# Edge messages summed into nodes: finished banks copied one window later, the next bank cleared behind the products, the gather's wait set to VectorE's second product

### Which function is being tuned?

```python
es = ys[dst]; ev = yv[dst]                     # gathered rows, 256 numbers each
m0a = wA * es * sh0
m0b = wD * jnp.einsum('eud,ed->eu', ev, sh1) * INV_SQRT3
m1a = wB[:, :, None] * es[:, :, None] * sh1[:, None, :]
m1b = wC[:, :, None] * ev * sh0[:, :, None]
mid_s = jnp.concatenate([m0a, m0b], axis=1)
mid_v = jnp.concatenate([m1a, m1b], axis=1)
ns = jax.ops.segment_sum(mid_s, src, num_segments=N)
nv = jax.ops.segment_sum(mid_v, src, num_segments=N)
```

### What was edited?

The copies are renumbered in ScalarE's order: before the scalings of step s it now makes copy 2(s-1)-1 in place of 2(s-1), and after them copy 2(s-1) in place of 2(s-1)+1. TensorE clears a window's next bank behind the window's products, where it did so ahead of them; its wait for copies is looser by one ahead of the products and unchanged ahead of the clear. GpSimd's wait for VectorE's products is looser by one.

```diff
             def gather(it, k):
                 s = TP * it + k
                 pool.wait_ge(pay_ld[k], 32 * it + 32)
-                free(pool, prod, 3 * (s + 1 - TP))
+                free(pool, prod, 3 * (s + 1 - TP) - 1)
                 free(pool, dot_rdy, s + 1 - TP)
...
             def older(it, k):
+                s = TP * it + k
+                if not isinstance(s, int) or s:
+                    evict(2 * s - 1)
+
+            def newer(it, k):
                 evict(2 * (TP * it + k))
-
-            def newer(it, k):
-                evict(2 * (TP * it + k) + 1)
 
             act.wait_ge(cleared, 4)
             ring_steps(act, (older, 1), (dot, 0), (newer, 1))
+            evict(2 * NS - 1)
             evict(2 * NS)
...
-                    free(pe, evicted, w - 1)
-                    clear(e.ring[:, bass.ds(then, 512)])
+                    free(pe, evicted, w - 2)
                     if h == 0:
                         pe.wait_ge(hot_rdy, 2 * s + 2)
                         pe.wait_ge(msg_rdy, s + 1)
...
                     mm.then_inc(summed, 1)
+                    free(pe, evicted, w - 1)
+                    clear(e.ring[:, bass.ds(then, 512)])
```

### Where does the old version spend its time?

How to read it: one execution, slowest core, us unless ns; L and a number is a source line. 1 busy time by engine, 2 the same in 40 slices (tenths; PEclk the granted TensorE clock), 3 DMA queues, 4 the chain that set the end, 5 groups by cost and what they waited for, 6 DMA issues and landing times. The chain is left out here.

```text
span 5186.3 us, 105328 instructions
## 1 busy us (share of the span) xinstructions
PE 4215.1 (81%) x16426; PEld 2353.3 (45%) x16427; DVE 3757.5 (72%) x8164; ACT 3198.2 (62%) x10234; POOL 3409.4 (66%) x3493
## 2 busy tenths in 40 slices
PE   4888999788888888588888888888788888873898
PEld 3666555566666666222222222222222222263566
DVE  8666666788888888577777777777777777757223
ACT  5454333477777776377767777777677777674221
POOL 4777777777777777677777767777776777613500
PEclk9999999999999999799999999999999999995899
DMA  4444444444444443466666666666666666650000
GB/s 135 141 154 154 152 150 152 138 132 135 132 134 132 133 133 125 130 192 191 192 186 190 187 187 187 194 190 193 184 194 187 189 191 187 185 172 14 29 16 26
DMA packets 496921, 781.30 MB, mean 151 GB/s; under 512 B 165703, under 2 KB 269767, under 8 KB 496844
## 3 DMA queue, kind: packets, MB, share of 16 engines
q0 software_dynamic: 159744, 441.38, 25.9%
q1 hardware_dynamic: 337100, 339.03, 24.2%
HBM read 518.04 MB, written 262.02 MB: 150 GB/s over the span
## 5 line engine op out<-in xcount | busy, mean ns | idle before, releaser
L1248 POOL DMA_INDIRECT region_c<-y_d,scratch x1712 | 1704.9, 996 | 705.4 <-issue 441.8
L1377 PE MATMUL ring<-region_c,scratch 128*128 128x512 f32 x3424 | 1739.5, 631 | 434.4 <-DVE region_c L1315 430.2
L545 POOL DMA_INDIRECT sorted_d<-scratch x1616 | 1592.8, 986 | 548.3 <-issue 493.5
L1047 PE MATMUL ring<-scratch 128*128 128x256 f32 x3232 | 897.4, 402 | 246.5 <-DVE scratch L636 153.9
L1377 PEld LDWEIGHTS ring<-region_c,scratch 128*128 128x128 f32 x3424 | 592.5, 193 | 1080.3 <-issue 1080.3
L1331 ACT ACTIVATE bank<-region_c,scratch 128x64 f32<-128x64 f32 x3424 | 954.9, 303 | 37.7 <-DMA region_c<-y_d,scratch 37.7
L1340 ACT ACTIVATE acc<-ring x857 | 507.5, 592 | 705.1 <-PE ring L1377 702.6
L1047 PEld LDWEIGHTS ring<-scratch 128*128 128x128 f32 x3232 | 577.4, 193 | 514.2 <-DVE scratch L636 220.5
L1331 ACT ACTIVATE scratch<-region_c,scratch 128x64 f32<-128x64 f32 x1712 | 574.3, 335 | 0.0
L1304 DVE TENSOR_TENSOR scratch<-bank,scratch 128x256 f32<-128x256 f32 x428 | 181.1, 423 | 400.2 <-ACT bank L1331 398.9
L1277 DVE TENSOR_TENSOR region_c<-region_c,scratch 128x512 f32<-128x512 f32 x428 | 294.4, 688 | 185.6 <-DMA region_c<-y_d,scratch 184.6
(11 more groups left out here) (316 smaller groups left out, 6316.9 us busy)
## 6 DMA issues: line engine op xcount, KB each, us to landing
scratch<-sorted_d SPq DMA_DIRECT2D x856, 262.0 KB
region_c<-y_d,scratch POOLq DMA_INDIRECT x1712
sorted_d<-scratch POOLq DMA_INDIRECT x1616
region_c<-conv_d SPq DMA_DIRECT2D x49, 384.0 KB
conv_d<-acc SPq DMA_DIRECT2D x72, 256.0 KB, 2.4
scratch<-in_a_dram SPq DMA_DIRECT2D x101, 64.0 KB
y_d<-acc SPq DMA_DIRECT2D x49, 128.0 KB
sc_d<-acc SPq DMA_DIRECT2D x49, 128.0 KB
```

Of the source, the lines that this page charges most:

```text
L545: pool.indirect_dma_start(e.sorted_d, bass.IndirectOffsetOnAxis(ap=idx[:, slot:slot + 1], axis=0), rows[:, slot], None).then_inc(put[slot] ...
L1047: mm = pe.matmul(bank_w[s][:, k * D:(k + 1) * D], h2T[h][:, q * P:(q + 1) * P], w3z[:, k], start=True, stop=True)
L1248: pool.indirect_dma_start(y[k][:, t], None, e.y_d, bass.IndirectOffsetOnAxis(ap=pay[k][:, t, DST:DST + 1].bitcast(U32), axis=0)).then_inc( ...
L1377: mm = pe.matmul(e.ring[:, bass.ds(now, 512)], hot[k][:, t], msg[k][:, t], start=False, stop=(t % 2 == 1), skip_group_check=True)
```

### How fast was the old version?

| what | value |
|---|---|
| time, median of 3 runs | 5177.17 us (5166.05 to 5177.95) |
| the profiled execution's own time | 5188.22 us |
| its span | 5186.3 us |
| mean granted TensorE clock, whole span | 0.958 |
| granted clock in five stretches of 400 us of this stage | 0.97 to 0.99 |
| busy: PE / DVE / ACT / POOL, whole span | 81% / 72% / 62% / 66% |
| busy in 3700 to 4100 us: PE / DVE / ACT / POOL | 334.39 / 303.52 / 281.67 / 283.18 us |
| indirect DMAs issued by POOL in that stretch | 285 |
| share of time that the 16 DMA engines are busy in it | 0.66, 188 GB/s |

### What did the forecast say?

The prediction took GpSimd's gathers and issue gaps, 5.18 us per step, as the bound once the circle through ScalarE opened. Of at most about 190 us it expected half: 5177 less about 92 gives 5085 us, range 5035 to 5165.

### Faster or slower?

The kernel needs nearly the same time, 0.36% less.

| what | before | changed |
|---|---|---|
| time, median of 14 runs each, side by side | 5178.19 us | 5160.53 us |
| ratio of changed to before, 95% interval | | 0.9964 (0.9954 to 0.9975) |
| profiled span | 5186.3 us | 5165.0 us |
| granted TensorE clock, 2500 to 4500 us | 0.97 to 0.99 | 0.95 to 0.97 |
| mean time of a step, gather to gather, 384 steps | 5.61 us | 5.55 us |

What follows compares the result with a forecast made beforehand.

Steps and rivals of the forecast that it cites:

- The circle of 10.58 us in two steps: Through TensorE, ScalarE and VectorE: 5.29 us per step; the change takes out 2.23, leaving 8.35 for two steps, 4.2 per step.
- half of its 190 us of idle: GpSimd, 2219 us of gathers and issue gaps against 2410 now: at most about 190 us can go, half expected.
- The waits for payload, 168.5 us: GpSimd's 160 waits for late payload, up to 4.1 us: they stay, eased partly by earlier loads, with DMA busy 0.66.
- the sum: Whole kernel: 5177 us less about 92, or 5085 us.
- GpSimd's floor of 5.18 per step: GpSimd's gathers, 1704.9 us busy plus 514 of issue gaps at about 0.3 each: 2219 us, 5.18 per step.
- The looser gather wait is worth nothing: GpSimd: no gain, as a gather of step s needs a load that waits for the messages of step s-4.
- The clear costs the same behind the products: TensorE: clearing the bank behind a window's products costs the same as ahead of them.
- the strongest way to the other side: TensorE: register loads behind a 0.39 us matmul bare 0.5 us per window, about 5260 us; chance of slower 0.07.
- Stretches at lower clock stay: TensorE: stretches at lower clock, where it is slower than GpSimd, remain; no size given.

### Why was the prediction wrong?

The main cause, first. The stage was held by two circles of nearly the same length, and the change opens one. The copies and their order on ScalarE made a circle of two steps (TensorE's products, ScalarE's copy and scalings, VectorE's messages), 5.29 us per step in a clean stretch. The other goes from a step's gathers over VectorE and the load of the payload (the edge rows) to the gathers three steps on. Its mean parts are 4.94 + 2.27 + 2.23 + 6.80 = 16.24 us, 5.41 per step in the changed kernel and 5.37 in the one before; where it closes it is 5.55 and 5.63. The forecast took GpSimd's own 5.18 per step as the next bound and stepped over it.

That VectorE's order closes this circle was shown by opening it. In the changed kernel, with the dot product ahead of VectorE's products and the one-hot halves between them, the time was 5076.41 us (ratio 0.984 to the kernel before), and GpSimd's wait for payload fell from 120.1 us to 6.5. With the load alone 0.86 us later, the changed kernel lost about 0.34 us per step. A third of the delay is 0.29, a half 0.43.

- *The circle of 10.58 us in two steps no longer binds.* Right. VectorE's wait for ScalarE fell from 362.0 to 35.2 us (2300 to 4500 us), and the renumbered copies alone give the whole gain (ratio 0.9954 against 0.9964 for the whole change). GpSimd's waits that lie two steps apart went from 53 to 10, those three apart from 83 to 98.
- *GpSimd then binds, and half of its 190 us of idle goes.* This step failed. GpSimd's idle time before its gathers went from 705.4 to 670.7, 35 us in place of about 92. The waits for payload, 168.5 us, were read as transfers that happen to be late, which earlier messages would ease and a DMA load of 0.66 would limit. They were back-pressure: with the dot product ahead they all but vanished, while the DMA engines were busy 0.68. The payload's wait for the messages of step s-4 looked like four steps of room. But VectorE begins its first product of a step, which needs that step's gathered rows, before it ends the messages of the step before; that takes one step away, and leaves three. VectorE's wait for gathered rows, 166.1 us before the change, rose to 478.9. (Half of 190 is 95; the sum took 92. The difference changes nothing.)
- *GpSimd's floor of 5.18 per step.* It took the gathers' length as fixed, at the mean of the kernel before (996 ns), and that length depends on which VectorE product a gather meets. With the dot product simply moved ahead, GpSimd waited for nothing and still took 5.61 per step, since the gathers were busy 1877.2 us in place of 1710.7 (5189.83 us in all). In the best order tried it was 5.35.
- *The looser gather wait is worth nothing.* Nothing speaks against it: with the copies alone, without it, the gain was the same. It was not measured by itself.
- *The clear costs the same behind the products.* Right: from first to second pair of products it is 2.23 us (3506.12 to 3508.35 in the trace after), as before. So the strongest way to the other side, register loads laid bare for 0.5 us per window, did not come about.
- *Stretches at lower clock stay.* Right, and there were more of them. The granted clock went from 0.97 to 0.99 down to 0.95 to 0.97, and 58 windows (before: 31) took over 2.6 us of TensorE in place of 1.98. What they cost is not told by the steps around them: such a window comes behind a long step and ahead of a short one (6.67 and 4.68 us from messages to messages, mean of a step 5.55). With half of the products left out the clock fell to about 0.65 and the ratio was 0.9957, so neither the products' time nor a low clock with half of them moved the kernel's time.

What stays open: why the load needs 6.8 us from the last message to the first gather, of which no run here takes a part away; and how the gain of 18 us divides between the circle of two steps that was opened and the gathers, which meet products less often where the circle of three closes (5.16 us for the four, 5.33 before).

### What carries over to other kernels?

Before a wait is priced, list every circle that passes through the stage, with its length and the number of steps in which it closes; opening one is worth only the distance to the next. Count those steps in each engine's program order, not by the number of buffers: an instruction of step s that stands in front of one of step s-1 makes the later step's data a condition of the earlier one's, and eats a buffer. A cheap first test is the spacing of an engine's waits in steps. Of GpSimd's waits of over 0.6 us in the changed kernel 98 of 126 lay three steps apart, and before the change 53 lay two and 83 three apart, of 159. It is a hint and no proof: in the kernel with the later load the same count gave 37, 64 and 75 for one, two and three. Shifting one link by a known time, as the later load did, tests the same thing by its cost.

### What did the runs show of the hardware?

GpSimd's gathers and VectorE's products get in each other's way. In the changed kernel 496 gathers began while VectorE's first or second product (L1277, L1284) ran, and took 1.12 us in the mean; the 1216 others took 0.95, all but two of them under 1.0. A slowed gather ended 0.82 us after the product did, so one that began in a product's last 0.1 us lost nothing. Over the 1712 gathers this is 87 us above 0.95 us each, and 257 us with the dot product simply moved ahead. In that kernel gathers begun under VectorE's third product (L1294) were slow as well, 1.43 us in 169 cases. In the changed kernel the 323 gathers begun under it kept 0.95 in the mean, and nearly all of these began at its very start or in its last 0.1 us. Gathers begun under VectorE's other instructions, the one-hot matrix (L1267) and the dot product (L1304, L1309, L1315), stayed at 0.95. The other way round, L1294 took 1.00 us in place of 0.95 in the 78 cases in which a gather began within 0.05 us of it.

The granted clock of TensorE did not go by its total idle time before its products. With the dot product ahead and the one-hot halves apart that idle was 368.5 us, and 367.3 in the changed kernel; the clock was 1.00 in the one and 0.95 to 0.97 in the other (2500 to 4100 us). With the dot product simply moved ahead it was 473.0 us, at a clock of 1.00. What differed is the longest single wait for messages in that stretch: 1.2 and 1.8 us in the two kernels at 1.00, 3.6 in the changed kernel. That the long waits are the reason was not tested by itself.
